# A four-layer graph network on one core: radial layers first, split path products, one-hots by VectorE, down products in one bank

## The chip, the cores and the metric

The kernel runs on one core of a Trainium2 chip, in one launch. The metric is the device time of that launch in microseconds (us), lower is better; the median of several executions is compared. The five engines are named as in the profile: PE (TensorE; PEld is its weight load), DVE (VectorE), ACT (ScalarE), POOL (GpSimd) and SP (SyncE, here only a queue of DMA issues).

## What is computed

128 nodes with 512 features, 4096 edges. Each of four layers takes h = relu(layernorm(x)) and adds its output to x:

```python
x = x + L0(h)   # pre-norm attention with an edge mask (8 heads), then MLP 512->2048->512
x = x + L1(h)   # edge messages, see below
x = x + L2(h)   # ((1+eps) h + sum of h[src] at dst) @ W1, relu, @ W2, + h   (512->1024->512)
x = x + L3(h)   # r = relu(h W1 + b1) W2 + b2 (512->64->512); r + sum of r over edges
# L1, for every edge:
h3  = three layers silu(h @ W) on edge_attr_8 (8 -> 64 -> 64 -> 64)   # "radial", no node data
tpw = h3 @ W_mlp4 / sqrt(64)                                          # 64 -> 4*128
s   = (x @ W_up)[src];  products of s, tpw and edge_attr_4, summed at dst, @ W_out
```

`h3` and `tpw` depend on edge data and weights alone, so they can be made at any time before the messages of L1.

## The kernel before, in words

Everything is in SBUF; the instruction streams of the five engines are written out by hand in one function, `gnn_stack`, and synchronised by semaphores. The 4096 edges are 32 chunks (`EC`) of 128.

The *path products* (`paths`, L851; matmul L860) make `tpw`: for each chunk a [64 x 128] block of the radial output `hid[2]` times `w4` [64 x 512], in fp32. Even chunks use rows 0 to 63 of the array, odd chunks rows 64 to 127, and chunk c goes to PSUM bank 4 + c % 4. They are spread over the program as filling: PE issues a few of them wherever another engine has to finish something (`T_V`, `T_SOFT`, ... on L31 are the chunk numbers between which each run lies). ACT copies each bank to `tpw` (L397), DVE does three (`by_dve`, L241), and `taken(c)` is the semaphore that says that chunk c has been copied; a product waits for `taken(c - 4)`, the last user of its bank.

The start: ACT queues four loads of edge features (`feat_wm1`, L382) and the radial weights `wm23` (L383), SP queues x, the indices, `cols` (biases, norm weights), `wqk`, `w4` and the rest (L267 to L282). PE runs 12 warming matmuls (L876), the first radial layer (L836), and then in this order a half of the second radial layer (`radial_pair`, L846), the transposes of the normalised x (`zn`, L830), the other half, and the query and key products (L893) with the third radial layer between them. DVE computes the two norms (L546 to L609; POOL does the power -1/2, `rstd`, L313), evicts `hT` (L623), makes the bf16 one-hots of source and target of 24 to 32 chunks (`onehot`, L615), and POOL makes 8 (L321). PE multiplies the one-hots to a matrix of edge counts (L902), then come scores (L909), `wv` (L918), the softmax on DVE and ACT, the transposes of its result (L926), attention output (L934) and the projection (L941). POOL meanwhile adds two bias rows (L326, L328) and makes the 32 fp32 one-hots `oh` for the scatter (L333).

The MLP of L0 (L970 to L983) is 16 steps: 4 fp32 products into a bank (L975), ACT writes relu twice (fp32 and rounded), DVE the rest of the rounding, and `down_block` (L951 to L963) multiplies two steps behind: three fp32r products (low x high, high x low, high x high) for each of two 256-column halves, in banks 3 and 4. L2's MLP uses the same helper in banks 3 and 6. The weights of the down products are split likewise: `w2_hi` by ACT (L448; the first two by DVE, L698), `w2_lo` by DVE (L688). `residual` (L558) adds the two halves to `xs` and takes statistics of each. After it PE transposes, makes the lift product (L995), and the last path products; then follow the 32 gathers (L1005, L1006) and scatters (L1014 to L1028), in which DVE forms `prod`, ACT rounds it to `ac_hi` and POOL subtracts to `ac_lo` (L366). The second and third quarter of each `tpw` are multiplied by a scalar of each edge (`times_y0`, L594, DVE; L360, POOL for the chunks in `y0_by_pool`) before the messages.

## Time and profile before

| | before |
|---|---|
| median of 3 runs (lowest to highest) | 176.86 us (176.41 to 177.03) |
| the profiled execution | 176.37 us, of which the span in the profile is 174.6 us |
| PE busy, x instructions | 162.8 us (93%), 959 |
| DVE, ACT, POOL busy | 131.8, 114.8, 102.0 us |
| chain that ended last, share of the span | PE 78%, DVE 10%, DMA 5%, ACT 2% |
| path products L860 | 64 instructions, 17.1 us busy |
| down products L957 to L959 (both MLPs) | 144 instructions, 42.2 us busy |

The profile shows one execution on the slowest core. A fp32 matmul stands in it as two instructions, a fp32r matmul as one. Matmuls are pipelined, so the distance between the starts of two is a better measure than the duration of one. Everything from 88.9 us to 143 us is the scatter loop, in which PE has no idle time.

### The profile page before, as it was taken

The page shows a single profiled execution, that of the slowest core. Times are in us where ns is not written, and L with a number is a line of the kernel's source. Part 1 is how long each engine was busy: PE and PEld are TensorE (multiplying, and loading weights), DVE is VectorE, ACT ScalarE, POOL GpSimd, SP SyncE. Part 2 cuts the span into 40 slices and gives each one's busy share as a digit, 9 for nine tenths or more (in the row PEclk, how much of TensorE's full clock was granted, in tenths as well). Part 3 has the DMA queues.
Part 4 walks back from the last instruction along what each step waited for, and adds up shares of the span by engine and source line. Part 5 has one row for each costly group of instructions (what it writes and reads, how often), then busy time and mean ns, then how long its engine had stood idle before and what let it go on. Part 6 is the DMA issues. An engine that isn't in the chain of part 4 may idle for free.

```text
span 174.6 us, 3330 instructions
## 1 busy us (share of the span) xinstructions
PE 162.8 (93%) x959; PEld 116.9 (67%) x961; DVE 131.8 (75%) x331; ACT 114.8 (66%) x301; POOL 102.0 (58%) x107
## 2 busy tenths in 40 slices
PE   7549999999999999999799999999999998999993
PEld 2105777454468999975367777777777756699861
DVE  2724996941659799976799999999999967775441
ACT  2045316883589778727899999999999951177200
POOL 2392729992392199909677777777776730760010
PEclk9957999999999999999999999999999999999999
DMA  6899999992571550000000093000000000000001
GB/s 148 327 409 428 422 417 422 420 398 56 180 300 23 222 206 36 0 4 0 0 0 4 0 353 131 0 0 0 0 4 0 0 0 0 4 0 0 0 4 60
DMA packets 4107, 21.73 MB, mean 124 GB/s; under 512 B 765, under 2 KB 1533, under 8 KB 2174
## 3 DMA queue, kind: packets, MB, share of 16 engines
q1 hardware_dynamic: 3822, 21.26, 31.7%
q10 hardware_dynamic: 272, 0.30, 0.6%
q8 instruction: 8, 0.13, 0.3%
q14 instruction: 5, 0.04, 0.1%
HBM read 21.30 MB, written 0.26 MB: 123 GB/s over the span
## 4 chain that ended last, share of the span: by engine, by line
PE 78%; DVE 10%; DMA 5%; ACT 2%; POOL 1%; ACTq 1%; issue 1%; DVEq 0%
PE bank L1014 11%; PE bank L975 8%; PE bank L860 8%; DMA wm<-in_wm 5%; PE bank L1028 4%; PE bank L1079 4%; PE bank L1025 4%; PE bank L1016 4%; PE bank L1005 4%; PE bank L1006 4%; PE bank L957 3%; DVE ohs L615 3%; PE bank L958 3%; PE bank L959 3%; PE bank L941 2%; PE bank L918 2%
## 5 line engine op out<-in xcount | busy, mean ns | idle before, releaser
L366 POOL TENSOR_TENSOR ac_lo<-prod,ac_hi 128x512 fp32r<-128x512 f32 x31 | 40.0, 1289 | 15.1 <-ACT ac_hi L471 15.1
L465 ACT ACTIVATE ysel<-oh,cols 128x128 f32 (+1 forms) x96 | 31.3, 394 | 0.0
L1014 PE MATMUL bank<-ysel,prod 128*128 128x384 f32 x64 | 25.9, 486 | 1.3 <-DVE prod L745 1.3
L313 POOL TENSOR_TENSOR rstd<-ve,neghalf 128x1 f32<-128x1 f32 x6 | 4.0, 664 | 34.2 <-DVE ve L542 34.2
L333 POOL TENSOR_SCALAR oh<-iota_row,end_f 128x128 fp32r<-128x128 f32 x32 | 20.7, 664 | 4.1 <-PE bank L893 4.1
L397 ACT ACTIVATE tpw<-bank 128x512 f32<-128x512 f32 x29 | 15.2, 605 | 10.5 <-PE bank L860 10.5
L471 ACT ACTIVATE ac_hi<-prod 128x512 fp32r<-128x512 f32 x31 | 19.4, 625 | 1.0 <-DVE prod L742 0.4
L348 POOL TENSOR_SCALAR gsel<-src_i,iota_p 128x512 fp32r<-128x512 int32 x8 | 13.9, 1756 | 6.8 <-DMA src_i<-in_srow 6.8
L1016 PEld LDWEIGHTS bank<-oh,prod 128*128 128x128 f32 x64 | 12.1, 189 | 8.5
L742 DVE TENSOR_TENSOR prod<-bank,tpw 128x384 f32<-128x384 f32 x32 | 17.4, 543 | 0.0
L860 PE MATMUL bank<-w,hid_c 64*128 64x512 f32 x64 | 17.1, 623 | 0.0
L975 PE MATMUL bank<-hT,w 128*128 128x128 f32 x128 | 16.7, 275 | 0.0
L745 DVE TENSOR_TENSOR prod<-tdot,tpw 128x128 f32<-128x128 f32 x32 | 16.6, 517 | 0.0
L975 PEld LDWEIGHTS bank<-hT,w 128*128 128x128 f32 x128 | 15.5, 191 | 0.8 <-ACT hT L403 0.8
L1014 PEld LDWEIGHTS bank<-ysel,prod 128*128 128x128 f32 x64 | 12.0, 188 | 4.5 <-ACT ysel L465 1.7
L1025 PE MATMUL bank<-ac_hi,oh 128*128 128x512 f32 x31 | 14.7, 473 | 0.0
L737 DVE TENSOR_TENSOR prod<-bank,tpw 128x256 f32<-128x256 f32 x32 | 13.1, 409 | 0.0
L1005 PE MATMUL bank<-xup_hi,gsel 128*128 128x512 f32 x32 | 12.8, 400 | 0.0
L1006 PE MATMUL bank<-xup_lo,gsel 128*128 128x512 f32 x32 | 12.7, 397 | 0.0
L1028 PE MATMUL bank<-ac_lo,oh 128*128 128x512 f32 x31 | 12.2, 394 | 0.4 <-POOL ac_lo L366 0.4
L1016 PE MATMUL bank<-oh,prod 128*128 128x128 f32 x64 | 12.3, 274 | 0.0
L688 DVE TENSOR_TENSOR w_lo<-w,w_hi 128x512 fp32r<-128x512 f32 x16 | 11.1, 692 | 1.6 <-ACT w_hi L448 1.5
(169 smaller groups left out, 375.4 us busy)
## 6 DMA issues: line engine op xcount, KB each, us to landing
w<-in_w SPq DMA_DIRECT2D x8, 1024.0 KB, 23.9
l2w<-in_l2w SPq DMA_DIRECT2D x2, 2048.0 KB, 7.7
wqk<-in_wqk SPq DMA_DIRECT2D x1, 2048.0 KB, 9.7
src_i<-in_srow SPq DMA_DIRECT2D x2, 1024.0 KB, 4.6
wv<-in_wv SPq DMA_DIRECT2D x1, 1024.0 KB, 12.0
wout<-in_wout SPq DMA_DIRECT2D x1, 1024.0 KB, 15.4
brow<-in_brow SPq DMA_DIRECT2D x1, 768.0 KB, 13.4
xs<-in_x SPq DMA_DIRECT2D x1, 256.0 KB, 3.1
```

What stands on the lines that cost most here:

```text
L333: pool.tensor_scalar(oh[:, c, :], iota_row[:, :], end_f[:, 1, c:c + 1], None, ALU.is_equal).then_inc(oh_ready, 1)
L366: pool.tensor_tensor(ac_lo[b][:, :], prod[b][:, 1:5, :].rearrange("p q u -> p (q u)"), ac_hi[b][:, :], ALU.subtract).then_inc(ac_left, 1)
L465: last = act.activation(ysel[k][:, m, :], one, ACT.Copy, scale=y_of(c, m + 1))
L471: act.activation(ac_hi[k][:, :], prod[k][:, 1:5, :].rearrange("p q u -> p (q u)"), ACT.Copy).then_inc(ac_rounded, 1)
L860: pe.matmul(P[4 + c % 4][:, :], hid[2][rows, s, col:col + 128], w4[rows, :], start=True, stop=True).then_inc(tpw_mm, 1)
L975: last = pe.matmul(P[f % 3][:, 0:128], w1[:, f // 4, j, f % 4 * 128:(f % 4 + 1) * 128], hT[:, j, :], start=j == 0, stop=j == DB - 1, skip_ ...
L1005: pe.matmul(P[k][:, :], sel, xup_hi[:, :], start=True, stop=False)
L1006: pe.matmul(P[k][:, :], sel, xup_lo[:, :], start=False, stop=True).then_inc(gathered, 1)
L1014: pe.matmul(P[7][:, 0:384], p[:, 0, :], ysel[k][:, :, :].rearrange("p m n -> p (m n)"), start=first, stop=last, skip_group_check=True)
L1016: d = pe.matmul(P[7][:, 384:512], p[:, 5, :], oh[:, c, :].bitcast(f32), start=False, stop=last, skip_group_check=True)
L1025: pe.matmul(P[6][:, :], oh[:, c, :], ac_hi[k][:, :], start=first, stop=False, skip_group_check=True)
L1028: pe.matmul(P[6][:, :], oh[:, c, :], ac_lo[k][:, :], start=False, stop=False, skip_group_check=True).then_inc(scattered, 1)
```

## The change

What it does, in the order of the program:

1. **Loads.** The fourth feature load and `wm23` go from ACT's queue to second and third place in SP's. `wqk` is loaded in two halves with `cols` between them; `wv` comes before `w4`. The last quarter of `w1` is loaded only once 16 path products are made (its place holds split radial output until then); the third bias row is loaded after the second set of transposes.
2. **Norm.** The variance of the second norm is taken from the unscaled relu output (`ve_z`), so the multiplication of `hn` by `rstd` leaves the chain and is done later, between one-hots.
3. **PE's start.** Four more warming matmuls after the first radial layer. The third radial layer's halves stand before query block 3 and key block 2.
4. **One-hots.** Steps of 4 chunks for the sources. `oh` is made by DVE, in four steps of 8 chunks between its softmax and attention work, no longer by POOL.
5. **Path products.** `hid[2]` and `w4` are split (ACT rounds: 4 + 1 instructions; POOL subtracts: 4 + 1, after all one-hots of DVE). `paths` takes chunks in pairs: three fp32r products for each of the two, alternating between row halves. They are spread anew: 0-4 now after `wv`, 4-6, 6-8, 8-18, 18-20 before the MLP, 20-26 after it, 26-28, 28-32. ACT evicts all but chunk 26. POOL does `times_y0` for nine of chunks 20 to 31, DVE for 28 and 29.
6. **Down products.** One bank (2 in L0, 3 in L2), 512 columns: three fp32r products instead of six. `residual` is one addition and one statistic over 512 columns. The wait before the third MLP step and that of chunk 24 for the residual go away. ACT rounds the first two blocks of `w2` too.

```diff
-T_V, T_SOFT, T_ATTN, T_PROJ, T_NORM2, T_MLP, T_NORM3, T_LIFT = 4, 8, 10, 12, 20, 22, 26, 28
+T_SOFT, T_ATTN, T_PROJ, T_NORM2, T_MLP, T_NORM3, T_HT = 4, 6, 8, 18, 20, 26, 28
+OH_STEP = 8
...
-        by_dve = (1, 2, 26)
+        by_dve = (26,)
+        y0_by_dve = (28, 29)
+        y0_by_pool = tuple(c for c in range(T_MLP, EC) if c not in by_dve + y0_by_dve)
...
             sp.dma_start(xs[:, :], x_d).then_inc(in_x, 16)
+            sp.dma_start(feat_wm1[96:96 + 2 * RB, :], feat_d[3, :, :]).then_inc(in_feat, 16)
+            sp.dma_start(wm23[:, :, :], wm23_d).then_inc(in_wm, 16)
             sp.dma_start(idx_i[:, :, :], idx_d).then_inc(in_idx, 16)
+            sp.dma_start(wqk[:, :, 0:D], wqk_d[:, :, 0:D]).then_inc(in_wqk[0], 16)
             sp.dma_start(cols[:, :], cols_d).then_inc(in_cols, 16)
-            sp.dma_start(wqk[:, :, :], wqk_d).then_inc(in_wqk, 16)
+            sp.dma_start(wqk[:, :, D:2 * D], wqk_d[:, :, D:2 * D]).then_inc(in_wqk[1], 16)
...
+            sp.wait_ge(tpw_mm, 2 * SBC)
+            sp.dma_start(w1[:, 3, :, :], w1_d[:, 3, :, :]).then_inc(in_w1[3], 16)
...
+            def split_hid(s):
+
+                pool.wait_ge(hid_rounded, s + 1)
+                pool.tensor_tensor(hid_lo[:, s, :], hid[2][:, s, :], hid_hi[s], ALU.subtract).then_inc(hid_split, 1)
+
+            pool.wait_ge(onehots, 2 * EC - POOL_OH)
+            split_hid(0)
+            pool.wait_ge(w4_rounded, 1)
+            pool.tensor_tensor(w4_lo[:, :], w4[:, :], w4_hi[:, :], ALU.subtract).then_inc(w4_split, 1)
+            for s in range(1, SB):
+                split_hid(s)
...
-            pool.wait_ge(qk_mm, 2)
-            scatter_rows(range(OH_EARLY))
             root(3)
-            scatter_rows(range(OH_EARLY, EC))
...
+            def residual(bank, made, n):
+
+                dve.wait_ge(made, 1)
+                dve.tensor_tensor(xs[:, :], P[bank][:, :], xs[:, :], ALU.add).then_inc(res_ready, 1)
+                dve.wait_ge(res_ready, n)
+                link(dve.bn_stats(stats[:, 0, :], xs[:, :]))
...
+            def scatter_rows(c):
+
+                dve.tensor_tensor(oh[:, c:c + OH_STEP, :], iota_row[:, :].unsqueeze(1).broadcast_to([128, OH_STEP, 128]),
+                                  end_f[:, 1, c:c + OH_STEP].unsqueeze(2).broadcast_to([128, OH_STEP, 128]),
+                                  ALU.is_equal).then_inc(oh_ready, OH_STEP)
...
-                for c in cs:
-                    s, half, col = c // SBC, c % 2, c % SBC // 2 * 128
-                    if c >= 4:
-                        pe.wait_ge(*taken(c - 4))
-                    if c == -(-T_MLP // 4) * 4:
-                        pe.wait_ge(res_ready, 2)
-                    rows = slice(64 * half, 64 * half + 64)
-                    pe.matmul(P[4 + c % 4][:, :], hid[2][rows, s, col:col + 128], w4[rows, :],
-                              start=True, stop=True).then_inc(tpw_mm, 1)
+                for c in cs[::2]:
+                    s, col = c // SBC, c % SBC // 2 * 128
+                    if c == 0:
+                        pe.wait_ge(w4_split, 1)
+                    if c % SBC == 0:
+                        pe.wait_ge(hid_split, s + 1)
+                    for k in (c, c + 1):
+                        if k >= 4:
+                            pe.wait_ge(*taken(k - 4))
+                    lo, hi = hid_lo[:, s, :], hid_hi[s]
+                    for n, (h, w) in enumerate(((lo, w4_hi), (hi, w4_lo), (hi, w4_hi))):
+                        for half in range(2):
+                            rows = slice(64 * half, 64 * half + 64)
+                            last = pe.matmul(P[4 + (c + half) % 4][:, :], h[rows, col:col + 128], w[rows, :],
+                                             start=n == 0, stop=n == 2)
+                            if n == 2:
+                                last.then_inc(tpw_mm, 1)
...
             radial_first()
+            keep_clock(4, 3)
             pe.wait_ge(in_wm, 16)
...
             for b in range(8):
+                if b == 3:
+                    radial_pair(2, 0)
                 if b == 4:
-                    radial_pair(2, 0)
+                    pe.wait_ge(in_wqk[1], 16)
+                if b == 6:
+                    radial_pair(2, 1)
...
-                for g in range(2):
-                    half = slice(g * 256, g * 256 + 256)
-                    out = P[banks[g]][:, 0:256]
-                    pe.matmul(out, lo, w_hi[j % 4][:, half], start=j == 0, stop=False)
-                    pe.matmul(out, hi, w_lo[:, j, half], start=False, stop=False)
-                    last = pe.matmul(out, hi, w_hi[j % 4][:, half], start=False, stop=j == n - 1)
...
+                pe.matmul(P[bank][:, :], lo, w_hi[j % 4][:, :], start=j == 0, stop=False)
+                pe.matmul(P[bank][:, :], hi, w_lo[:, j, :], start=False, stop=False)
+                pe.matmul(P[bank][:, :], hi, w_hi[j % 4][:, :], start=False, stop=j == n - 1)\
+                  .then_inc(step if j < n - 1 else done, 1)
```

## Rows read from the trace of the kernel before

**Rows 1.** Page, part 2: granted TensorE clock in tenths, 40 slices of 4.365 us

```profile
PEclk9957999999999999999999999999999999999999
```

**Rows 2.** DMA issues: tile, queue, KB of one, us from issue to landing

```profile
wqk<-in_wqk SPq DMA_DIRECT2D x1, 2048.0 KB, 9.7
```

**Rows 3.** Timeline, PE, 0 to 54 us: start, us, line, operation, idle before it

```profile
7.93 1.66 PE L836 MATMUL bank<-feat_wm 16*128 16x512 f32 x8 [2.11 <-DMA feat_wm<-in_feat]
12.13 1.98 PE L846 MATMUL bank<-hid_a,wm 64*64 64x512 f32 x8 [2.54 <-DMA wm<-in_wm]
...
16.17 3.83 PE L893 MATMUL bank<-hT,wqk 128*128 128x128 f32 x32
...
27.79 1.16 PE L909 MATMUL bank<-qkT 64*128 64x128 f32 x16
...
30.60 3.70 PE L918 MATMUL bank<-wv,hT 128*128 128x512 f32 x8
...
44.33 4.40 PE L860 MATMUL bank<-w,hid_c 64*128 64x512 f32 x16
...
49.24 1.13 PE L860 MATMUL bank<-w,hid_c 64*128 64x512 f32 x4
50.30 2.94 PE L975 MATMUL bank<-hT,w 128*128 128x128 f32 x24
53.68 0.36 PE L957 MATMUL bank<-w_hi,hid_lo 128*128 128x256 f32 x1 [0.43 <-issue]
```

**Rows 4.** Timeline, DVE, 0 to 40 us

```profile
5.97 0.49 DVE L550 TENSOR_SCALAR hn<-hn,rstd 128x512 f32<-128x512 f32 x1 [0.51 <-POOL rstd L313]
...
8.26 0.60 DVE L609 TENSOR_SCALAR zn<-hn,mv,rstd 128x512 f32<-128x512 f32 x1 [0.57 <-POOL rstd L313]
...
16.20 5.64 DVE L615 TENSOR_TENSOR ohs<-iota_rb,end_f 128x1024 bf16<-128x1024 bf16 x3
21.76 1.21 DVE L615 TENSOR_TENSOR ohd<-iota_rb,end_f 128x1024 bf16<-128x1024 bf16 x1
...
35.19 0.91 DVE L670 TENSOR_SCALAR prob<-prob,srec 128x128 f32<-128x128 f32 x4
```

**Rows 5.** Timeline, POOL, 17 to 89 us

```profile
18.51 2.24 POOL L328 TENSOR_TENSOR xs<-xs,brow 128x512 f32<-128x512 f32 x1
...
79.36 4.53 POOL L360 TENSOR_SCALAR tpw<-tpw,cols 128x256 f32<-128x256 f32 x5
...
87.55 1.28 POOL L366 TENSOR_TENSOR ac_lo<-prod,ac_hi 128x512 fp32r<-128x512 f32 x1 [1.09 <-ACT ac_hi L471]
```

**Rows 6.** Timeline, ACT and PEld, 44 to 50 us, beside the run of path products

```profile
45.48 3.04 ACT L397 ACTIVATE tpw<-bank 128x512 f32<-128x512 f32 x6 [3.60 <-PE bank L860]
...
46.62 0.29 PEld L860 LDWEIGHTS bank<-w,hid_c 64*128 64x128 f32 x2 [0.19 <-ACT tpw L397]
```

**Rows 7.** Timeline, PE: fp32r products of 256 and of 512 columns, start to start

```profile
55.48 0.28 PE L958 MATMUL bank<-w_lo,hid_hi 128*128 128x256 f32 x1
55.60 0.28 PE L959 MATMUL bank<-w_hi,hid_hi 128*128 128x256 f32 x1
...
84.06 0.39 PE L1006 MATMUL bank<-xup_lo,gsel 128*128 128x512 f32 x1
84.29 0.40 PE L1005 MATMUL bank<-xup_hi,gsel 128*128 128x512 f32 x1
```

**Rows 8.** Timeline, DVE: additions from PSUM and statistics, 512 columns and halves

```profile
44.43 0.69 DVE L682 TENSOR_TENSOR xr<-bank,un 128x512 f32<-128x512 f32 x1 [3.99 <-PE bank L941]
45.16 0.69 DVE L572 BATCH_NORM_STATS2 stats<-xr 128x6 f32<-128x512 f32 x1
...
76.70 0.76 DVE L563 TENSOR_TENSOR xs<-bank,xs 128x256 f32<-128x256 f32 x2 [0.38 <-PE bank L959]
77.38 0.74 DVE L567 BATCH_NORM_STATS2 stats<-xs 128x6 f32<-128x256 f32 x2
```

**Rows 9.** Timeline, PE: the first low part of a scatter

```profile
88.88 0.50 PE L1028 MATMUL bank<-ac_lo,oh 128*128 128x512 f32 x1 [0.39 <-POOL ac_lo L366]
```

More of the change, by code:

```diff
@@ L196, in gnn_stack @@
         in_srow = [sem(f"in_srow_{g}") for g in range(2)]
-        in_w4, in_brow, in_wqk, in_wv, in_wout = (sem(f"in_{n}") for n in ("w4", "brow", "wqk", "wv", "wout"))
-        in_small = sem("in_small")
+        in_w4, in_brow, in_wv, in_wout = (sem(f"in_{n}") for n in ("w4", "brow", "wv", "wout"))
+        in_wqk = [sem(f"in_wqk_{g}") for g in range(2)]
+        in_small, in_brow2 = sem("in_small"), sem("in_brow2")
         in_w1 = [sem(f"in_w1_{j}") for j in range(4)]
@@ L380, in _, with radial @@
         def _(act):
-            for s in range(SB):
+            for s in range(3):
                 act.dma_start(feat_wm1[32 * s:32 * s + 2 * RB, :], feat_d[s, :, :]).then_inc(in_feat, 16)
-            act.dma_start(wm23[:, :, :], wm23_d).then_inc(in_wm, 16)
             act.preload_act_table(ACT.Silu)
-            def radial(layer):
-                for s in range(SB):
+            def radial(layer, ss=range(SB)):
+                for s in ss:
                     act.wait_ge(rad_mm, SB * layer + s + 1)
@@ L411, in _, with round_hid @@
             radial(1)
-            radial(2)
+            def round_hid(s):
+                act.wait_ge(rad_act, 2 * SB + s + 1)
+                act.activation(hid_hi[s], hid[2][:, s, :], ACT.Copy).then_inc(hid_rounded, 1)
+            radial(2, (0, 1))
+            round_hid(0)
+            round_hid(1)
+            radial(2, (2, 3))
+            act.wait_ge(in_w4, 16)
+            act.activation(w4_hi[:, :], w4[:, :], ACT.Copy).then_inc(w4_rounded, 1)
+            round_hid(2)
+            round_hid(3)
             act.preload_act_table(ACT.Exp)
-            tpw_out(range(0, 1))
             for g in range(2):
@@ L475, in _ @@
             weigh(0, 0, True)
-            tpw_out(range(T_NORM3, EC))
+            tpw_out(range(T_MLP, T_NORM3 - 2))
+            act.wait_ge(hT_ready, 3)
+            act.activation(hT[:, 2:4, :], P[1][:, 0:256], ACT.Copy).then_inc(hT_act, 1)
+            tpw_out(range(T_NORM3 - 2, EC - 1))
             first_product(0, 0)
+            tpw_out(range(EC - 1, EC))
             weigh(1, 1, True)
@@ L640, in _ @@
             qk_bias(0)
-            for c in range(8, EC - POOL_OH, 8):
+            for c in range(0, EC - POOL_OH, 8):
                 onehot(1, ohd, c, 8)
+            dve.tensor_scalar(hn[:, :], hn[:, :], rstd[:, :], None, ALU.mult).then_inc(h_ready, 1)
             qk_bias(1)
@@ L912, in _ @@
                         last.then_inc(scores_mm, 1)
-            pe.wait_ge(in_w4, 16)
-            pe.wait_ge(rad_act, 3 * SB)
-            paths(range(0, T_V))
             pe.wait_ge(in_wv, 16)
@@ L919, in _ @@
             last.then_inc(v_mm, 1)
-            paths(range(T_V, T_SOFT))
+            paths(range(0, T_SOFT))
             pe.wait_ge(v_ready, 1)
@@ L990, in _ @@
             transposes(views, 4, two_banks, hT_ready)
-            paths(range(T_NORM3, T_LIFT))
+            paths(range(T_NORM3, T_HT))
             pe.wait_ge(hT_act, 5)
@@ L996, in _ @@
             last.then_inc(lift_mm, 1)
-            paths(range(T_LIFT, EC))
+            paths(range(T_HT, EC))
             pe.wait_ge(lift_ready, 1)
```

185 lines of the change are left out of this document (88 added, 97 removed).

## The prediction

> **What bounds the kernel now.** I read the page first, then the chain of waits, then the timelines engine by engine. PE is the bound nearly everywhere, so what counts is PE work and the few places where PE idles or runs slowly. The reader is to see three things. First, the start: the granted clock is down in the slices from 8.7 to 17.5 us [rows 1], after two idle stretches, 2.11 us for the features and 2.54 us for the radial weights [rows 3]. Second, PE's steps from there to the MLP at 50.30, into which 22 path products are laid [rows 3]. Third, what happens beside a long run of path products: the weight loads of PE wait for ACT's evictions [rows 6]. The scatter loop (88.9 to 143 us) is PE alone and the change leaves its instructions as they are.
>
> **Start: 5.3 us.** Before, the query products begin at 16.17 and the scores end at 27.79 + 1.16 = 28.95 [rows 3]. The warming matmuls end at 7.93 - 2.11 = 5.82. Features and `wm23` are now queued ahead of `wqk`, so I take both waits as gone: first radial layer 5.9 to 7.0; ACT's first two evictions, 0.5 each [rows 6], to 8.1, covered by the four warming matmuls; half of layer 2 in half of the 1.98 us that it took at half clock, 1.2 GHz [rows 1, 3], to 9.1; transposes at full clock to 9.7; the other half to 10.8. `zn` is no limit: it was ready at 8.26 + 0.60 = 8.86 and loses the 0.51 us wait and the 0.49 us multiplication [rows 4], so 7.9. `wqk` landed at 2.1 + 9.7 = 11.8 as a whole [rows 2]; half of it, queued 0.5 us later, I take at 7.6 to 9.6, `cols` just behind, needed at 9.7. If they come as late as 11.8, it costs 2.0 us. From 10.8 to the end of the scores PE has the same work; before it took 28.95 - 16.17 = 12.8. So the scores end at 23.6, 5.3 earlier.
>
> The one-hots must keep up. They were the last thing awaited before the counts: three steps beside POOL's bias additions took 5.64 us, one alone 1.21 [rows 4]. The additions now come later, so DVE needs about 0.8 (hT, y0) + 28 chunks at 1.21/8 = 4.3 + 0.7 + 3 x 1.2, 9.3 us from 9.8: ready at 19.8 with a short wait for the keys, before PE's 20.6. Cover 0.8 us.
>
> **Path products.** A chunk in fp32 costs PE 4.33/8 = 0.54 us, a pair 50.30 - 49.24 = 1.06 [rows 3]. It would be twice 3.63/4 = 0.91 if the two row halves did not overlap, which the four `wv` products give for one full product [rows 3]. So halves overlap in fp32. No row shows fp32r on row halves. A fp32r product of 512 columns steps by 84.29 - 84.06 = 0.23 us [rows 7]. Bounds for a pair: 3 x 0.23 = 0.70 with overlap, 6 x 0.23 = 1.40 without. I take 0.70, nearest to the row on row halves; the weight loads of fp32r steps fit into 0.12 us [rows 7], so two fit into each 0.23. PE saves 0.36 x 16 = 5.8 us. But ACT evicts at (3.04 - 0.6)/5 = 0.49 us a chunk [rows 6], so in a long run a pair goes at 0.98 after the first two pairs; before, PE already waited for ACT there [rows 6]. The saving shows only in the short runs.
> The Trainium skill (TensorEngine Tiling (Array Packing), PSUM Bottleneck) says this against the change: tiling speeds up TensorE and not the emptying of PSUM, which may become the bound. The trace agrees, by the wait for ACT; ignoring it, the sum would be some 5 us better (rival C).
>
> **Scores to MLP: 0.7 us.** Times from the end of the scores. `wv` 3.6, paths 0-4 to 5.0 (before: 8 chunks there). The softmax ended at 35.19 + 0.91 - 28.95 = 7.15 [rows 4]. DVE now has a step of `oh` in it (1.2 us alone) in place of two evictions (0.69 for an operation of that size [rows 8]); but POOL's seven subtractions and additions, about 1.3 each, run from 19.8 to 29, over it. The nearest row is 5.64/3 = 1.88 a step [rows 4], for which one POOL addition took 2.24 [rows 5]. Price 0 to 1.1, taken 0.7. So PE's transposes end at 8.0, with 2 to 3 us of PE idle. Then paths 4-6, attention output to 9.8, paths 6-8, projection 10.6 to 14.2 (before 15.4), with 8 chunks done (before 12). The splits of POOL and the roundings of ACT are done by then. Paths 8-18: the first pair is ready for ACT at 15.05, chunk 13 is out at 18.1, so the fifth pair ends at 18.85 (5 x 0.70 = 3.5 had PE alone set it). DVE's norm is done 3.2 after the projection, under it. Transposes to 19.6, paths 18-20, ACT's hT: MLP at 20.65, against 50.30 - 28.95 = 21.35 before [rows 3], with two chunks fewer done. The second to fourth step of `oh` lie under PE's projection: no cost; without that cover 1.2 each.
> The Trainium skill (SBUF — State Buffer, Who interferes with whom) says that a VectorE instruction with two SBUF inputs contends with a GpSimd one that reads SBUF. By the 5.64 us row it holds here; by the steps alone, the sum would be 0.7 better.
>
> **MLPs: 0.8 us.** Six fp32r products of 256 columns at 0.119 [rows 7] are 0.71, three of 512 at 0.233 are 0.70: 0.015 x 24 = 0.36 us. The 0.43 us before the first down product [rows 3] goes: DVE no longer rounds `w2`, and POOL's addition no longer lies beside it. `w1`'s last quarter is queued at the eighteenth path product, about 23 us before its use; `l2w1` behind it, no limit before L2; the source rows land as early after their issue as before, so POOL's `gsel` moves with the MLP.
>
> **After the MLP: -0.3 us.** One addition and one statistic take 0.69 + 0.69 [rows 8], all after the last product. The halves took 0.76 + 0.74, with the first addition under the last products [rows 8]. So norm and root are 0.3 later. Then POOL is the chain: nine multiplications at 4.53/5 = 0.91 from 79.36 + 0.3 [rows 5] end at 87.8, the first `ac_lo` (1.28) at 89.1, and PE's low part starts at 89.15, before 88.88 [rows 9]. PE's six path products (0.7, 0.7, then ACT's pace) and the later ones end before that; ACT's last evictions are 0.7 us earlier, which POOL swallows. Twelve chunks instead of ten cost nothing more.
>
> **After L2: -0.3 us** for its residual. The third bias row is there 100 us early.
>
> Sum: 5.3 + 0.7 + 0.36 + 0.43 - 0.27 - 0.26 = 6.3 us, against the profiled execution of 176.37: 170.1, span 168.3. The median of the runs is 0.5 higher than that execution; I put the median after at 170.3.
>
> **Rivals.**
> A. The start pays less. The clock falls in spite of the filling, or `wqk`/`cols` are late. For: the clock fell within 3 us of the warming matmuls' end and stayed down till about 15, over dense work [rows 1, 3]. Against: the idle stretches that went before it are gone. At half clock from 8.4 to 11.5 PE loses half of 3.1, 1.5; to 15 it loses 3. Time 171.8 to 173.3.
> B. Row halves in fp32r do not overlap (the other side). A pair takes 1.40, 0.70 more. In the idle of the softmax 2.8 us of it hide, and in ACT's pace another; paths 8-18 take 7.0, MLP at 24.5 after the scores, 3.9 later; after the MLP six and two products before the lift add 2.2 and the last four 0.8 more. Together 6.9: 177.0, from a pair of 1.35 on no gain is left, and 178 if pairs need 1.5. Against: the 1.06 of fp32.
> C. Path products pay in full, because ACT catches up elsewhere: 5.8 in place of 0.7 - 0.3: 165 to 168. Against: the wait for ACT [rows 6].
> D. DVE and POOL don't collide (subtractions end sooner or DVE goes first), loads all early: 168.2 to 169.3.
> E. The change doesn't do what it says at a joint: the splits come late for the first paths, or attention's waits add up, 1 to 3 us of PE idle: 171.3 to 173.5.
>
> **How the numbers follow.** Forecast (169.3 to 171.3) 0.50; A 0.22; B 0.08; C 0.05; D 0.10; E 0.05. The time is the forecast's, 170.3. The range takes A, D and most of E, 168.0 to 173.4, and leaves out B and C. About 0.3% (0.5 us) is what a measurement of this kernel can tell from no change. Only B comes near the old time: 0.03 within, 0.05 slower; faster 0.92.
>
> **What would show it.** Query products at 10.8 with the granted clock at full from the start; `wm` no longer waited for. Counts at 20.6, waiting for PE and not for the one-hots. Pairs of path products 0.70 apart in short runs and ACT at 0.49 in 8-18. A DVE step of `oh` of 1.9 to 2.3 beside POOL in the softmax. MLP steps of 1.59. The first `ac_lo` after nine POOL multiplications. It is wrong if the pair takes over 1 us in a short run, if the clock is down after 9 us, or if PE idles over 3 us between `wv` and the transposes.

## The result, and the profile after

| | before | after |
|---|---|---|
| median of the runs, us | 176.75 (176.41 to 177.03) | 174.31 (174.12 to 174.53) |
| span of the profiled execution, us | 174.6 | 172.3 |
| ratio | | 0.9853, 95% interval 0.9815 to 0.9891 |

The change makes the kernel faster by 1.5%. The forecast was 170.3 with a range from 168.0 to 173.4, so the sign was right and the size was not: 2.4 us came where 6.3 were expected, and the time lies outside the range.

The page of the changed kernel, busy time and granted clock:

```profile
PE 160.9 (93%) x925; PEld 116.3 (67%) x925; DVE 133.7 (78%) x329; ACT 119.3 (69%) x310; POOL 89.8 (52%) x82
...
PEclk9999999789999999999999999999999999999999
```

The dip of [rows 1] is gone from the start, and a new one stands in the eighth and ninth slice, near 32 us. Where the time went is read from PE's timeline of the changed kernel (start, us, engine, line, operation, idle time before it):

```profile
5.62 1.14 PE L879 MATMUL bank<-feat_wm 16*128 16x512 f32 x8
...
8.00 1.09 PE L889 MATMUL bank<-hid_a,wm 64*64 64x512 f32 x8 [0.28 <-ACT hid_a L412]
...
10.69 2.92 PE L949 MATMUL bank<-hT,wqk 128*128 128x128 f32 x24
...
22.22 1.16 PE L964 MATMUL bank<-qkT 64*128 64x128 f32 x16
...
31.00 1.38 PE L978 MATMUL bank<-ident,prob 128*128 128x128 f32 x8 [2.40 <-ACT vn L459]
32.31 0.79 PE L909 MATMUL bank<-w_hi,hid_lo 64*128 64x512 f32 x2
...
33.89 1.85 PE L986 MATMUL bank<-probT,vn 128*64 128x128 f32 x16
...
36.56 3.70 PE L993 MATMUL bank<-wout,oT 128*128 128x512 f32 x8
40.19 0.50 PE L909 MATMUL bank<-w_hi,hid_lo 64*128 64x512 f32 x2
...
42.42 0.51 PE L909 MATMUL bank<-w_hi,hid_lo 64*128 64x512 f32 x2 [0.57 <-ACT tpw L420]
...
45.50 0.66 PE L873 MATMUL bank<-ident,zn 128*128 128x128 f32 x4
47.64 0.50 PE L909 MATMUL bank<-w_hi,hid_lo 64*128 64x512 f32 x2 [1.48 <-ACT tpw L420]
...
48.53 2.94 PE L1021 MATMUL bank<-hT,w 128*128 128x128 f32 x24
...
74.11 0.50 PE L909 MATMUL bank<-w_hi,hid_lo 64*128 64x512 f32 x2
...
86.46 0.50 PE L1072 MATMUL bank<-ac_lo,oh 128*128 128x512 f32 x1 [0.61 <-POOL ac_lo L388]
```

Against [rows 3, 9], cut at the same places of the program (gains are positive). Before, the MLP ended at 76.88, where the next path products begin:

```profile
76.88 1.99 PE L860 MATMUL bank<-w,hid_c 64*128 64x512 f32 x8
```


| stretch | before | after | gain | forecast |
|---|---|---|---|---|
| to the end of the scores | 28.95 | 22.22 + 1.16 = 23.38 | 5.57 | 5.3 |
| scores to MLP | 21.35 | 48.53 - 23.38 = 25.15 | -3.80 | 0.7 |
| MLP | 26.58 | 74.11 - 48.53 = 25.58 | 1.00 | 0.79 |
| MLP to the first low part | 12.00 | 86.46 - 74.11 = 12.35 | -0.35 | -0.27 |
| the rest (scatter, L2, end) | | | -0.12 | -0.26 |

The sum is 2.3, the difference of the spans. Four of the five terms came within 0.3 us. One, scores to MLP, is 4.5 us worse than forecast, and that is more than the whole error. It splits into four pieces, by the forecast's own working: the transposes end at 32.31 - 23.38 = 8.9 and not 8.0 (0.9 lost); from there to the projection 4.25 and not 2.6 (1.65); paths 8 to 18 take 45.50 - 40.19 = 5.31 and not 4.65 (0.66); transposes and pair 18, 19 take 3.03 and not 1.8 (1.23).

DVE's timeline of the changed kernel, through the softmax:

```profile
22.72 1.19 DVE L688 TENSOR_SCALAR mask<-adj 128x128 f32<-128x128 f32 x1
...
25.00 0.69 DVE L701 TENSOR_REDUCE smax<-prob 128x4 f32<-128x512 f32 x1
25.72 0.58 DVE L702 TENSOR_SCALAR smax<-smax 128x4 f32<-128x4 f32 x1
...
27.66 1.13 DVE L702 TENSOR_SCALAR smax<-smax 128x4 f32<-128x4 f32 x1
28.70 1.21 DVE L707 TENSOR_TENSOR oh<-iota_row,end_f 128x1024 fp32r<-128x1024 f32 x1
```

POOL's timeline beside it:

```profile
22.56 3.72 POOL L346 TENSOR_TENSOR hid_lo<-hid_c,hid_hi 128x512 fp32r<-128x512 f32 x3
26.23 1.28 POOL L357 TENSOR_TENSOR un<-hn,brow 128x512 f32<-128x512 f32 x1
27.47 1.29 POOL L359 TENSOR_TENSOR xs<-xs,brow 128x512 f32<-128x512 f32 x1
```

A scaling of four numbers a partition takes 1.13 us, and ends at 28.8 with POOL's bias addition beside it (27.47 and 1.29). The first scaling ends at 26.3 with the last subtraction. The reduction of 512 numbers at 25.00 takes its usual 0.69. The step of `oh` that the forecast had priced beside POOL takes 1.21, as alone: POOL is done at 28.76.

The granted clock in that place, windows of the changed kernel (window, its length, busy time of PE, PEld, DVE, ACT and POOL, granted clock, DMA share, GB/s):

```profile
30.00:32.00 2.00, 1.00 (x8) 0.85 (x8) 1.93 (x10) 1.91 (x6) 0.00 (x0) 1.00 1.05 430
32.00:33.00 1.00, 1.00 (x6) 0.68 (x7) 1.00 (x2) 0.58 (x2) 0.00 (x0) 0.53 0.96 401
...
34.00:35.00 1.00, 1.00 (x10) 1.00 (x12) 0.00 (x0) 1.00 (x2) 0.00 (x0) 0.50 0.97 398
35.00:36.00 1.00, 1.00 (x12) 0.76 (x10) 0.21 (x1) 0.08 (x1) 0.00 (x0) 0.76 1.03 392
```

PE had idled for 2.40 us up to 31.00. From 32.1 to 35.5 it ran at the lower of its two levels, 1.2 GHz.

### The profile page after: what moved, and what is told of

It reads as the page before. It is cut to its first block, busy times and chain, and to the rows that moved or that the text cites. A ratio compares the mean times of both kernels' runs of the same rounds, so it can differ in the third digit from the quotient of the medians.

```text
span 172.3 us, 3259 instructions
## 1 busy us (share of the span) xinstructions
PE 160.9 (93%) x925; PEld 116.3 (67%) x925; DVE 133.7 (78%) x329; ACT 119.3 (69%) x310; POOL 89.8 (52%) x82
## 4 chain that ended last, share of the span: by engine, by line
PE 73%; ACT 7%; POOL 7%; issue 6%; DVE 5%; ACTq 0%; DVEq 0%; POOLq 0%
PE bank L1058 9%; PE bank L1021 8%; POOL tpw L382 5%; PE bank L949 5%; PE bank L1123 4%; PE bank L909 4%; PE bank L1072 3%; PE bank L1049 3%; PE bank L1050 3%; PE bank L1008 3%; PE bank L1006 3%; PE bank L1007 3%; PE bank L1069 3%; PE bank L1060 3%; PE bank L927 3%
## 5 line engine op out<-in xcount | busy, mean ns | idle before, releaser
L332 POOL TENSOR_TENSOR rstd<-ve,neghalf 128x1 f32<-128x1 f32 x5 | 3.4, 686 | 40.0 <-DVE ve L586 40.0
L420 ACT ACTIVATE tpw<-bank 128x512 f32<-128x512 f32 x31 | 16.4, 598 | 6.7 <-PE bank L909 6.5
L370 POOL TENSOR_SCALAR gsel<-src_i,iota_p 128x512 fp32r<-128x512 int32 x8 | 13.2, 1670 | 13.5 <-DMA src_i<-in_srow 13.5
L1021 PEld LDWEIGHTS bank<-hT,w 128*128 128x128 f32 x128 | 16.3, 191 | 1.5 <-issue 0.4
L732 DVE TENSOR_TENSOR w_lo<-w,w_hi 128x512 fp32r<-128x512 f32 x16 | 11.7, 733 | 1.9 <-ACT w_hi L467 1.8
L497 ACT ACTIVATE tdot<-bank,cols 128x128 f32<-128x128 f32 x32 | 11.5, 358 | 0.2
L780 DVE SCALAR_TENSOR_TENSOR tdot<-bank,cols,tdot 128x128 f32<-128x128 f32 x32 | 10.9, 340 | 0.3 <-ACT tdot L497 0.3
## 6 DMA issues: line engine op xcount, KB each, us to landing
brow<-in_brow SPq DMA_DIRECT2D x1, 512.0 KB, 10.8
```

The lines of the kernel that those rows point to most:

```text
L1021: last = pe.matmul(P[(0, 1, 3)[f % 3]][:, 0:128], w1[:, f // 4, j, f % 4 * 128:(f % 4 + 1) * 128], hT[:, j, :], start=j == 0, stop=j == DB ...
```

## The experiments

All are edits of the changed kernel unless it is said otherwise. Each stands beside runs of the kernel before on the same chip; its median there was 177.30, 176.77, 177.39 and 176.87 in the four groups of runs, so ratios compare better than times.

### Does POOL hold up the softmax, and does the idle PE lose its clock?

POOL's last three subtractions and its bias additions wait for the softmax:

```diff
+            pool.wait_ge(probT_dve, 1)
             for s in range(1, SB):
                 split_hid(s)
```

> The changed kernel, with POOL's three later subtractions (quarters 1 to 3 of the radial output) and its two bias additions made to wait until VectorE has evicted its half of the transposed softmax. The first quarter and w4 stay where they are. Theory (collision): POOL's subtractions hold up VectorE's small scalar operations in the softmax (mask 1.19 us where it took 0.22 before, the second negated maximum 1.13 where it took 0.38); without them the transposes of the softmax end 2 us earlier, PE idles under 1 us before them, the granted clock stays at full and the products after it take 0.70 and 1.0 instead of 1.58 and 1.78: 3.3 us in all, 171.0. Rival (VectorE's own work): the one-hot step that now lies in the softmax and the order of ACT's evictions make it late, POOL is innocent: mask stays at about 1.2, no gain, 174.3.

Measured: 170.93 us, ratio 0.9632 (0.9578 to 0.9687). DVE in that kernel:

```profile
23.63 0.22 DVE L689 TENSOR_SCALAR mask<-adj 128x128 f32<-128x128 f32 x1
...
25.05 0.69 DVE L702 TENSOR_REDUCE smax<-prob 128x4 f32<-128x512 f32 x1
25.77 0.17 DVE L703 TENSOR_SCALAR smax<-smax 128x4 f32<-128x4 f32 x1
...
27.29 0.17 DVE L703 TENSOR_SCALAR smax<-smax 128x4 f32<-128x4 f32 x1
```

and PE:

```profile
29.71 1.24 PE L979 MATMUL bank<-ident,prob 128*128 128x128 f32 x8 [0.20 <-ACT vn L460]
```

The mask takes 0.22 for 1.19, the scalings 0.17 for 0.58 and 1.13, PE idles 0.20 for 2.40, and the clock stays at 1.00. Scores to MLP take 21.4 us for 25.15. One wait in POOL's queue is worth 3.4 us by the medians, 3.9 by the ratios. The Trainium skill (SBUF — State Buffer, Who interferes with whom) says that scalar operations and copies of VectorE can enter a mode with two ports that shuts out GpSimd and is shut out by it for a whole instruction, and that a reduction never contends. The rows agree: 1.19 against 0.22 for the mask, 0.69 in both for the reduction.

The second run leaves POOL alone and fills PE's idle time with warming matmuls:

```diff
             paths(range(0, T_SOFT))
+            pe.wait_ge(max_ready, 2)
+            keep_clock(10, 3)
             pe.wait_ge(v_ready, 1)
```

> The changed kernel, with 10 warming matmuls on PE (into the bank of the second half of the scores, already read) between the first path products and the transposes of the softmax, where PE idled for 2.40 us. Nothing else moves. Theory (the idle stretch costs the clock as well): the granted clock, 0.5 from 32 to 35.6 us in the changed kernel, stays at full, and the transposes, two path products and attention output take 3.1 us instead of 4.7: 1.5 us faster, 172.8. Rival (the slow products were slow for another reason, such as waits on operands): the same time, 174.3.

Measured: 173.74 us, ratio 0.9821 (0.9760 to 0.9881); the same window of that kernel:

```profile
34.00:35.00 1.00, 1.00 (x18) 0.85 (x16) 0.54 (x1) 1.00 (x3) 0.00 (x0) 1.00 0.97 400
```

The softmax is as slow as before the edit (mask 1.18, second scaling 1.13), the clock is full, and scores to MLP take 23.65, 1.5 less. Of this the time shows only 0.6, inside the interval, since the start of this profile was 0.9 longer (below).

That the warming matmuls kept the clock up is not shown by this. A kernel further down, `wqk` whole, has no filling in that place and the same idle time, and in its profile the clock stays full all the same:

```profile
32.15 1.29 PE L977 MATMUL bank<-ident,prob 128*128 128x128 f32 x8 [2.40 <-ACT vn L458]
```

Its scores to MLP take 48.16 - 24.53 = 23.63. Of the four executions of the changed kernel with chunk 15 early (next section), which isn't filled either, two have a mean granted clock of 0.99 and take 173.1 and 173.2 us, and two have 1.00 and take 172.3; and one of the four filled ones has 0.99 and takes 174.8, where the others take 173.5 to 173.7. So the idle stretch was followed by the fall in some executions and not in others, filled or not. What decides it was not tested. The two profiles without the fall are ones whose first products were slow, with the query products at 11.59 and 11.84 for 10.69, which is why the full clock shows so little in the time. Where the idle stretch was gone (POOL late, or no split), every execution had a mean clock of 0.995 or more.

So of the 3.7 us that the first run takes out of this stretch, 1.5 are the clock, as both comparisons with a full clock have it, and 2.2 the late softmax itself (the transposes begin 7.62 after the scores, and 5.42 with POOL late). Both hang on what POOL does beside the softmax, its subtractions and bias additions.

### Chunk 15

I had read ACT's order wrongly. With `T_NORM2` now 18, its list ahead of the norm's output ends at chunk 14; chunk 15 comes behind it, and pair 18, 19 needs its bank.

```diff
-            tpw_out(range(T_PROJ, T_NORM2 - 3))
+            tpw_out(range(T_PROJ, T_NORM2 - 2))
             act.wait_ge(hT_ready, 2)
             xn_out(C_LN2W, C_LN2B)
-            tpw_out(range(T_NORM2 - 3, T_MLP))
+            tpw_out(range(T_NORM2 - 2, T_MLP))
```

> The changed kernel, with ACT evicting path product 15 before instead of after the wait for the second set of transposes. Theory: PE's pair 18/19 waited 1.48 us for that eviction, which stood in ACT's order behind the normalised x (which needs the transposes). With it in front, the pair follows the transposes at once and the MLP starts 1.4 us earlier: 172.9. Rival: the MLP's start is set by ACT's eviction of hT or by the rounding of its first block, and the pair's wait is cover for that: under 0.3 us, 174.1.

Measured: 172.73 us, ratio 0.9736 (0.9679 to 0.9793). The wait of 1.48 is gone: transposes 45.84, pair 18, 19 at 46.42, MLP at 47.39. Both edits together:

> Both edits together: POOL's later subtractions after the softmax and chunk 15 evicted first. If the two losses are separate and make up the miss of the forecast, their gains add: 3.3 + 1.4 = 4.7 us, 169.6 us, near the forecast of 170.3. If one of them hides the other (the scatter of the gains ends at a common limit such as ACT's pace in the run of path products), less than 4 us: 170.5 or more.

Measured: 169.91 us, ratio 0.9567 (0.9509 to 0.9625), scores to MLP 44.50 - 24.54 = 19.96. PE in that kernel:

```profile
37.57 0.50 PE L910 MATMUL bank<-w_hi,hid_lo 64*128 64x512 f32 x2
...
39.81 0.50 PE L910 MATMUL bank<-w_hi,hid_lo 64*128 64x512 f32 x2 [0.57 <-ACT tpw L421]
...
42.95 0.66 PE L874 MATMUL bank<-ident,zn 128*128 128x128 f32 x4
```

The two gains nearly add. That is about the time which the forecast had for the change itself (170.3): a wait and two ranges bring back what the change had lost.

### What are the split products worth?

Path products in fp32 as in the kernel before; no roundings, no subtractions. One wait changes with them: a chunk waits for its own bank, where a split pair waits for both of its banks before its first product. Everything else is as changed:

```diff
-                    for k in (c, c + 1):
+                    for half in range(2):
+                        k = c + half
                         if k >= 4:
                             pe.wait_ge(*taken(k - 4))
...
-                    for n, (h, w) in enumerate(((lo, w4_hi), (hi, w4_lo), (hi, w4_hi))):
-                        for half in range(2):
-                            last = pe.matmul(..., h[rows, col:col + 128], w[rows, :], start=n == 0, stop=n == 2)
+                        pe.matmul(..., hid[2][rows, s, col:col + 128], w4[rows, :], start=True, stop=True)
```

> The changed kernel with the path products whole again: one fp32 product of 64 rows for a chunk, two instructions in the profile, in place of three fp32r ones, and without ACT's five roundings and POOL's five subtractions; places and pairs as in the changed kernel. Theory (the split costs more than it brings here): PE needs 0.36 us more a pair only in the short runs 0-4, 4-6, 6-8, 26-28 (0.7 + 0.36 + 0.36 + 0.15, 1.6 in all; in 8-18 and 20-26 ACT sets the pace, and 28-32 lies under DVE's work), while the collision in the softmax and the fall of the clock go (-3.3): 1.7 faster, 172.6. Rival (the split pays as its arithmetic says, 0.36 x 16 = 5.8 us less PE work): slower than the changed kernel, 176 or more.

Measured: 172.16 us, ratio 0.9743 (0.9679 to 0.9806). Taking the split out makes the changed kernel faster by 2.1 us. The same with chunk 15 early:

> Path products in fp32 without roundings and splits (172.16 in its own run), with chunk 15 evicted ahead of the norm's output as well. Theory (the split is worth its shorter products only once its own work on POOL is out of the softmax's way): the pair's wait of some 1.5 us goes here too, giving 170.7 to 171.2, still 0.8 to 1.3 above the split kernel with POOL held back (169.6 to 169.9). Rival (the split brings nothing even then): 169.6 to 169.9. The other rival (ACT's evictions, not the products, set this run of paths, so chunk 15 early gains nothing): 172.1.

Measured: 170.08 us, ratio 0.9589 (0.9535 to 0.9644), against 0.9567 for the split kernel with POOL late and chunk 15 early. PE in that kernel:

```profile
36.87 5.38 PE L883 MATMUL bank<-w,hid_c 64*128 64x512 f32 x20
42.18 0.66 PE L850 MATMUL bank<-ident,zn 128*128 128x128 f32 x4
...
43.82 2.94 PE L993 MATMUL bank<-hT,w 128*128 128x128 f32 x24
```

I had expected 0.8 to 1.3 us between the two; scores to MLP give 43.82 - 23.49 = 20.33 against 19.96, 0.4. The run of paths 8 to 18 takes 42.18 - 36.87 = 5.31 in fp32 and 42.95 - 37.57 = 5.38 split. What PE saves there it waits. The weight loads of the fp32 run show how its chunks wait:

```profile
38.67 0.29 PEld L883 LDWEIGHTS bank<-w,hid_c 64*128 64x128 f32 x2 [0.65 <-ACT tpw L408]
39.16 0.29 PEld L883 LDWEIGHTS bank<-w,hid_c 64*128 64x128 f32 x2 [0.19 <-ACT tpw L408]
```

From the fifth chunk on, each starts when its own bank is empty, 0.49 us apart, and ACT's eight evictions in a row take 4.03 us. In the split kernel both chunks of a pair start together (39.81), once both banks are empty, and the same eight evictions take 4.28 us.

Is it ACT's pace and the late norm that hide the saving? The next two kernels start from the fastest one (below). In both, DVE evicts chunk 11 while it waits for the norm's root, and `w2`'s first split moves behind the norm; in the split one POOL keeps only its second and third subtraction ahead of the norm.

```diff
-        by_dve = (26,)
+        by_dve = (11, 26)
...
                 stat(1)
+                if n == 3:
+                    tpw_out(by_dve[:1])
                 dve.wait_ge(rstd_ready, n)
```

> The fastest kernel so far (168.4: POOL late, chunk 15 early, 8 warming products, two of the multiplications with y0 on DVE), with what sets the run of paths 8 to 18 taken away on both sides: POOL splits only the second quarter and the third ahead of the norm and the fourth behind it, DVE splits its first piece of w2 behind the norm, and DVE evicts chunk 11 in its wait for the norm's root, so that ACT evicts one chunk less in this run. Theory (the split's shorter products were hidden behind ACT's 0.53 us a chunk and a late norm): the run of five pairs takes 4.1 to 4.5 us in place of 5.36, and the time falls by about 1.0, to 167.2 to 167.6. Rival (a run of path products is bound by PE's own steps or waits that this leaves): 5.2 or more and 168.2 to 168.6.

> The same kernel with the path products in fp32, without roundings and splits. Theory: PE's own 1.06 us a pair are the bound here, so the run takes 5.3 us with the help for ACT as without it; the time is 168.3 to 168.9, and the split is worth 1.0 to 1.5 us against it once ACT and the norm are out of the way, where it was worth 0.4 before. Rival (what the split saves is given back by its own work in any case): no more than 0.4 between the two.

Measured: split 169.98 us, ratio 0.9588 (0.9539 to 0.9636); fp32 169.91 us, ratio 0.9630 (0.9568 to 0.9692). The theory fell for the split: its run takes 43.08 - 37.76 = 5.32 us and not 4.1 to 4.5. In fp32 it takes 5.16. PE in the split kernel:

```profile
39.99 0.50 PE L915 MATMUL bank<-w_hi,hid_lo 64*128 64x512 f32 x2 [0.57 <-ACT tpw L422]
...
42.19 0.50 PE L915 MATMUL bank<-w_hi,hid_lo 64*128 64x512 f32 x2 [0.37 <-ACT tpw L422]
```

and ACT beside it:

```profile
38.77 1.57 ACT L422 ACTIVATE tpw<-bank 128x512 f32<-128x512 f32 x3 [2.42 <-PE bank L915]
40.96 2.07 ACT L422 ACTIVATE tpw<-bank 128x512 f32<-128x512 f32 x4 [0.62 <-PE bank L915]
```

ACT now waits for PE (0.62) and PE for ACT (0.57, 0.37) in turn. From the start of a pair to ACT's first eviction of it are 0.97 us (39.99 to 40.96), two evictions one after the other take 2 x 0.52, and 0.19 later the next pair starts in the same two banks: 2.2 us, 39.99 to 42.19. Each such round carries two pairs, as there are four banks: 1.1 a pair, where the products alone need 0.70. It is this round trip of the banks that sets the split run; one eviction given away elsewhere leaves it as long. The fp32 run has its waits by the chunk and another bound: five pairs in 5.16 us are 1.03 a pair, PE's own pace, as expected there. Scores to MLP are 44.64 - 24.70 = 19.94 and 42.90 - 22.73 = 20.17: split or not, 0.2 us, and the times of this group don't tell the two apart.

The comparison leaves a rival. The split pair waits for two evictions where the fp32 chunk waits for one, so the split's shorter products may have lost by the wait that was written with them and not by ACT. A split pair whose chunks wait for a bank each was not tried, nor were two engines that evict one pair side by side.

One more property of the pair. Six products were issued as three of rows 0 to 63 and then three of rows 64 to 127, in the kernel with POOL late and chunk 15 early:

```diff
-                    for n, (h, w) in enumerate(((lo, w4_hi), (hi, w4_lo), (hi, w4_hi))):
-                        for half in range(2):
+                    for half in range(2):
+                        for n, (h, w) in enumerate(((lo, w4_hi), (hi, w4_lo), (hi, w4_hi))):
```

> The kernel of e4 (POOL's later subtractions after the softmax, chunk 15 evicted first), with the six products of a pair in another order: three for rows 0 to 63, then three for rows 64 to 127, instead of alternating. Theory (halves overlap only where neighbours in PE's order use different halves): a pair takes up to 1.40 instead of 0.70 in a run, at least 1.17 when only one neighbour overlaps; 5 to 7 us more PE work, of which some 3 hide behind waits: 172 to 174. Rival (the order doesn't matter, as PE runs ahead with the other half's loads and products): 0.70 a pair as before and 169.9.

Measured: 169.62 us, ratio 0.9588 (0.9524 to 0.9652), the same as with alternation. PE's timeline:

```profile
28.41 0.40 PE L910 MATMUL bank<-w_hi,hid_hi 64*128 64x512 f32 x2
28.64 0.40 PE L910 MATMUL bank<-w_hi,hid_lo 64*128 64x512 f32 x2
28.87 0.40 PE L910 MATMUL bank<-w_lo,hid_hi 64*128 64x512 f32 x2
```

The theory fell here. The records, in order of start, stand in twos of the same operands, though the program issues them in threes: products of the other row half start beside the first ones, three instructions ahead of their turn.

### What is the start made of?

Without the four warming matmuls after the first radial layer:

```diff
-            keep_clock(4, 3)
```

> The changed kernel without the four warming matmuls after the first radial layer. PE then idles about 1.3 us there instead of 0.3. Theory (an idle of that length does not bring the clock down; 2.1 and 2.4 us did): the same time, 174.3, granted clock at full in the whole start. Rival (they hold the clock up): it falls to half by 9 us, as before, and the start takes 2 to 3 us more: 176 to 177.

Measured: 174.59 us, ratio 0.9891 (0.9823 to 0.9959); PE idles for 1.25 us up to 8.29, and the clock does not fall there. The matmuls that I had let carry rival A do nothing.

The fourth features and `wm23` back on ACT's queue:

```diff
-            sp.dma_start(feat_wm1[96:96 + 2 * RB, :], feat_d[3, :, :]).then_inc(in_feat, 16)
-            sp.dma_start(wm23[:, :, :], wm23_d).then_inc(in_wm, 16)
```

(and the same two on ACT)

> The changed kernel with the fourth feature load and the radial weights issued by ACT again, fourth and fifth in its order, as in the kernel before; SP's order is otherwise that of the change. Theory (the place of these two loads is the start's gain): the features land at 7 to 8 us and the weights at about 12, the clock is down from 8 to 15 us, transposes end at 15 instead of 9.7, and 5 of the 5.6 us that the start had gained are gone: 179. Rival (the gain came from the shorter norm and from splitting wqk): the start loses under 1 us, 175.

Measured: 174.87 us, ratio 0.9895 (0.9830 to 0.9959). The query products start at 11.10, 0.41 later, where 179 us were expected. Then `wqk` in one transfer of 2 MB:

```diff
-            sp.dma_start(wqk[:, :, 0:D], wqk_d[:, :, 0:D]).then_inc(in_wqk[0], 16)
             sp.dma_start(cols[:, :], cols_d).then_inc(in_cols, 16)
-            sp.dma_start(wqk[:, :, D:2 * D], wqk_d[:, :, D:2 * D]).then_inc(in_wqk[1], 16)
+            sp.dma_start(wqk[:, :, :], wqk_d).then_inc(in_wqk[0], 16)
```

> The changed kernel with the query and key weights in one transfer of 2 MB again, behind the column values as in the kernel before; the fourth features and the radial weights stay first on SP. Theory (splitting this transfer is what the start lives on: its halves land 6.9 us after their issue, the whole took 9.7): features and radial weights are ahead of it and on time, so the radial layers stay at 5.6 and 8.0 us, but the query products at 10.69 must wait for all 2 MB, to about 12.7 to 13.5; time 176.0 to 177.0. Rival (the halves change nothing): query products at 10.7 to 11.1, time 174.3.

Measured: 174.05 us, ratio 0.9805 (0.9741 to 0.9868): nothing lost. The query products start at 11.84, without a wait for `wqk`; the difference to 10.69 is in the first products (the 12 warming ones take 5.30 us for 4.51, the features' 1.48 for 1.14). And both together, the loads as before the change:

> As the run with the weights in one transfer, and the fourth features and the radial weights back on ACT's queue: all loads that the start needs are issued as in the kernel before, with the radial layers still first on PE. Theory (the 2 MB transfer holds up the small ones behind it, and moving them or splitting it are two cures for the same thing): the radial weights land 9.5 us after their issue again, the second radial layer starts at 12.1, the query products at about 15.0 (1.09+0.66+1.09 behind it), 4.3 later than 10.69: 178.5. Rival (the early start comes from the order on PE and the shortened norm, not from loads): second radial layer at 8.4 to 9, query products by 11.5, time 174.5 to 175.

Measured: 181.21 us, ratio 1.0252 (1.0168 to 1.0335). PE of the last kernel:

```profile
8.26 1.14 PE L877 MATMUL bank<-feat_wm 16*128 16x512 f32 x8 [1.78 <-DMA feat_wm<-in_feat]
...
13.04 1.98 PE L887 MATMUL bank<-hid_a,wm 64*64 64x512 f32 x8 [2.61 <-DMA wm<-in_wm]
```

and its DMA issues (tile, queue, KB, us from issue to landing):

```profile
wqk<-in_wqk SPq DMA_DIRECT2D x1, 2048.0 KB, 10.2
...
wm<-in_wm ACTq DMA_DIRECT2D x1, 128.0 KB, 10.4
```

The query products start at 17.49, 6.8 later than after the change; I had expected 15.0, without the half clock that follows the two idle stretches (the radial layer takes 1.98 for 1.09). Either edit alone costs 0.6 us at most by the medians, both cost 6.9. `wm23` on ACT's queue lands in 5.8 us beside `wqk` in halves and in 10.4 beside the whole; ahead of `wqk` on SP's queue it takes 3.4 to 3.6. So the change holds two cures for one illness, and either is enough. The Trainium skill (DMA: Bandwidth & Descriptors, Queues, rings and completion order) says that a DMA engine takes turns between its queues a whole packet at a time; larger packets on SP's queue would make ACT's small load wait as the rows show. The profiles agree as far as they go: in the first 20 us SP's queue moved 6.26 MB in 1262 packets with `wqk` whole, and 6.38 MB in 2193 with the halves and the small loads on ACT's queue. That the size of the packets is the cause was not tested apart.

### The fastest kernel

POOL late and chunk 15 early, 8 warming products for 12, and two of POOL's nine multiplications with y0 on DVE:

```diff
-WARM = 12
+WARM = 8
-        y0_by_dve = (28, 29)
+        y0_by_dve = (20, 21, 28, 29)
```

> POOL held back until the softmax is over and chunk 15 early (169.9 in its own run), with 8 warming products for 12, and two of POOL's nine products with y0 (chunks 20 and 21) done by DVE in its idle 1.44 us behind the third norm. Theory: the warming products end about 1.5 us earlier, so that the first radial layer waits for its features (landed by 4.9) and the query products start 0.4 to 0.8 earlier (the norm's transposes, whose input is ready near 8.1, are next); POOL's chain ends 1.8 earlier, but ac_hi, ready 0.3 before POOL is, becomes the bound, so the first low part comes 0.3 earlier; together 168.9 to 169.3. Rival (8 products don't keep the clock up until the radial layers): the first products run at half clock, the query products start later than 11, and the time is 170 or more.

Measured: 168.36 us, ratio 0.9478 (0.9420 to 0.9537), the best of all, with the query products at 10.12. The first low part comes at 37.84 after the MLP's start, where it was 38.06, so of POOL's 1.8 us 0.2 arrive. But three of its executions took 168.0 to 168.4 and one 170.6, and the two later kernels with 8 warming products are as wide: 168.6 to 170.3 and 168.9 to 171.2. This shows in a profile too. PE of the profiled execution here:

```profile
5.05 1.14 PE L882 MATMUL bank<-feat_wm 16*128 16x512 f32 x8 [0.28 <-DMA feat_wm<-in_feat]
```

and of the kernel in which DVE evicts chunk 11 (split), with the same start:

```profile
5.13 2.09 PE L885 MATMUL bank<-feat_wm 16*128 16x512 f32 x8 [0.36 <-DMA feat_wm<-in_feat]
7.15 1.89 PE L923 MATMUL bank<-warm 128*128 128x512 bf16 x4
```

The same instructions take 1.14 or 2.09 us, and the query products start at 10.12 or 12.02. The windows of the profile read a granted clock of 1.00 here in both. But they read 1.00 also where the trace holds no record of the clock, and its first record, of the full clock, lies at 5.08 us in the first of the two and at 9.76 in the second, in the middle of the products that get faster (8.97, eight products in 1.45 us for 1.09). So the slow products fit the lower clock, 1.2 GHz, up to that record. In the profiles with 12 warming products the first record lies between 4.1 and 7.2 us, the features' products take 1.14 to 1.49 us, and the query products start at 10.69 to 11.85 where the loads are on time. With 8 they start at 10.04, 10.12 and 12.02. Eight gain up to 1 us and stake 2; why the clock rises so late in one execution was not tested.

## Why the prediction was right and wrong

**The start** was right: 5.57 for 5.3, query products at 10.69 for 10.8, clock full. Some of that is luck: other profiles with the same start have them at 10.81 to 11.85, by the first products alone. Its reason was incomplete, too. I took the two loads' place in the queue as the cause; the runs show that halving `wqk` would have done it alone, and that one of the two is needed, or the change ends 2.5% above the old time (181.2). Rival A had the filling as its hinge, which moves nothing (174.6 without).

**The pair of path products** was right inside a run, 0.70 (28.41 to 28.64 is one of its three steps), and rival B is out. But a pair alone between other products takes 0.89 (35.67 to 36.56 in the changed kernel) against 1.06 in fp32, so the saving of 0.36 a pair was too much for the short runs of two chunks.

**Scores to MLP** failed, 4.5 us of it, in four steps.

1. "Price 0 to 1.1, taken 0.7" for POOL beside the softmax: I looked for the collision at the one-hots (`oh`), where the row with 5.64 us [rows 4] had shown it, and did not ask which other DVE instructions lie beside POOL's. The step of `oh` took 1.21 and not "1.9 to 2.3", as POOL was done by then. What was struck were the mask and the two scalings, 0.97 + 0.41 + 0.96 = 2.3 us over the values without POOL, all of it ahead of the second half's exponentials.
2. "2 to 3 us of PE idle" stood in my working, and its effect on the clock at a price of nothing. The idle was 2.40, the clock fell behind it, and that cost 1.5 us: 25.15 in this stretch against 23.65 and 23.63 in two kernels with the same idle or a filled one whose clock stayed full. In the first part I had myself read the fall after 2.5 us of idle [rows 1, 3] and used it only at the start.
3. Paths 8 to 18 at 4.65: I took ACT's 0.49 a chunk as the pace, from a kernel in which each chunk waits for its own bank. The change makes a pair wait for two, and the run takes 5.31, from the round trip of the banks.
4. The last pair at once: `tpw_out`'s range misread, 1.48 us of waiting.

Rival E named "attention's waits add up" at 171.3 to 173.5 and a chance of 0.05. The late softmax is of its kind. The clock, the round trip and the misread range are not in it, and the time went past its end.

**Rival C** is out. The rows went further than my sum. With collisions, clock and chunk 15 out of the way, the split saves 0.2 to 0.4 us between scores and MLP, where ten of the sixteen pairs lie, and with them the kernel is 2.1 us slower by it (174.31 against 172.16). The Trainium skill (TensorEngine Tiling (Array Packing), PSUM Bottleneck) names the emptying of PSUM as what may become the bound; the run of paths bears it out, 5.31 us in fp32 and 5.38 split. Rival D (no collision) came about only by edits: POOL late gave 170.9 alone and 169.9 with chunk 15.

**The MLP** was right: steps of 1.58 (52.82 to 54.40), no wait ahead of the first down product; 1.00 for 0.79. **After the MLP** was right: -0.35 for -0.27. POOL's nine multiplications took 8.23 us without a gap and the low part waited for POOL. With two taken away only 0.2 came: `ac_hi` of ACT, close behind, set the first low part then.

The sum is thus a start that carried the change, and a stretch behind it that took more than half of it back, because I had priced it by the nearest rows and not by its own instructions and waits.

## What to carry to other kernels

When work moves to POOL, list every DVE instruction that lies beside it, the tiny ones first: a scaling of four numbers can take as long as POOL's addition of 512. Idle time that appears on PE is priced twice, once as itself and once as what the clock may lose in the next microseconds, and one profile does not settle the second: look at the mean clock of every execution. Before splitting or shortening products that fill few banks, draw one bank's round: product, evictions in their order, next product, and which evictions the next product really has to wait for. And ask of a comparison whether the edit changes a wait besides the work.

## What was unexpected of the hardware

- Products on row halves don't keep the order of issue between the halves: three and three ran as pairs, in the same time (169.6 against 169.9 us).
- An idle stretch of 1.25 us at the start left the granted clock at 1.00. One of 2.40 us before the transposes was followed by 0.50 from 32.1 to 35.5 us in the changed kernel and by no fall in the kernel with `wqk` whole; with chunk 15 early, two executions of four had a mean clock of 0.99 and took 0.8 us longer.
- The first products run at half their later speed for a time that differs from one execution to the next: eight products on the features took 2.09 us in one profiled execution and 1.14 in another with the same start, with the first record of the full clock at 9.76 and at 5.08 us. Twelve warming products take 4.20 to 5.30 us by it.
- A small load on another queue waits longer beside one transfer of 2 MB than beside two of 1 MB, 10.4 against 5.8 us.
